# Expert rows scattered back to the tokens inside the expert loop, and constant products on TensorE in the waits around it

### What does this kernel compute?

```python
def _L1_ffn_ref(h, gate_w, gate_b, w1, b1, w2, b2):
    B, L, D = h.shape                      # here 32, 128, 64
    E = gate_w.shape[1]                    # 8 experts
    T = B * L
    C = max(1, math.ceil(CAPACITY_FACTOR * T / E))   # 640
    x = h.reshape(T, D)
    probs = jax.nn.softmax(x @ gate_w + gate_b, axis=-1)
    idx = jnp.argmax(probs, axis=-1)
    prb = jnp.take_along_axis(probs, idx[:, None], axis=1)[:, 0]
    one_hot = jax.nn.one_hot(idx, E, dtype=jnp.float32)
    pos = (jnp.cumsum(one_hot, axis=0) * one_hot).sum(-1).astype(jnp.int32) - 1
    kept = pos < C
    pos_safe = jnp.where(kept, pos, C)
    buf = jnp.zeros((E, C, D), dtype=h.dtype).at[idx, pos_safe].set(x, mode='drop')
    hmid = jax.nn.relu(jnp.einsum('ecd,edf->ecf', buf, w1) + b1[:, None, :])
    ybuf = jnp.einsum('ecf,efd->ecd', hmid, w2) + b2[:, None, :]
    pos_g = jnp.minimum(pos, C - 1)
    y_tok = ybuf[idx, pos_g] * (prb * kept)[:, None]
    y = y_tok.reshape(B, L, D)
    return jnp.nan_to_num(y, nan=0.0, posinf=10000.0, neginf=-10000.0)
...
h = h + _L1_ffn_ref(_layernorm(h, axis=-1), ...)
```

### What does the change do?

Each row that goes to `slots_x` carries its token's number and its probability in two more columns, so the rows are 66 values wide; empty slots hold the number 4096, which lies outside the output. VectorE weights and mends each expert's rows in the expert loop, and GpSimd scatters them from there to `y_rows`, in token order; rows outside are skipped. `y_rows` is zeroed at the start. At the end SyncE loads `y_rows` in eight plain transfers, and VectorE only adds. TensorE multiplies constants (a bf16 identity and the causal mask, 512 columns) into a PSUM bank that is not read: `awake(6)` or `awake(12)` after each step of the last batch's tail, `awake(34)` ahead of the first expert and `awake(6)` behind its transposes.

```diff
+WARM, AWAKE = 34, 6
...
-        slots_x = nc.dram_tensor("slots_x", [SLOTS, D], F32, kind="Internal").ap()
-        slots_y = nc.dram_tensor("slots_y", [SLOTS, D], F32, kind="Internal").ap()
+        slots_x = nc.dram_tensor("slots_x", [SLOTS, D + 2], F32, kind="Internal").ap()
+        y_rows = nc.dram_tensor("y_rows", [NB * P, D], F32, kind="Internal").ap()
...
+            for k in range(4):
+                sp.dma_start(y_rows.rearrange("(a p r) d -> a p r d", a=4, p=P)[k],
+                             empty_rows[:, 0:NB // 4, 0:D]).then_inc(zero_filled, 16)
...
-                    sp.wait_ge(exT_psum, e + 1)
+                    sp.wait_ge(exT_ready, e * 2 + 2)
                     load_x(e + 2, q)
                     sp.wait_ge(eh_ready, e * FC + FC)
                     load_first_map(e + 2, q)
                     sp.wait_ge(ey_ready, e + 1)
-                    store_y(e)
                     load_second_map(e + 2, q)
-            for e in (NE - 2, NE - 1):
-                sp.wait_ge(ey_ready, e + 1)
-                store_y(e)
+            sp.wait_ge(y_scattered, 16 * NE * ETILES)
+            for g in range(YGROUPS):
+                sp.dma_start(y_tok[:, g * YB * D:(g + 1) * YB * D],
+                             y_rows.rearrange("(p b) d -> p (b d)", p=P)[:, g * YB * D:(g + 1) * YB * D]).then_inc(y_loaded[g], 16)
...
-                                        in_=xm[:, 0:D], in_offset=None, bounds_check=SLOTS - 1,
+                                        in_=xm[:, 0:D + 2], in_offset=None, bounds_check=SLOTS - 1,
...
-            pool.wait_ge(ey_stored, 16 * NE)
-            for b in range(NB):
-                pool.indirect_dma_start(out=y_tok[:, b * D:(b + 1) * D], out_offset=None, in_=slots_y,
-                                        in_offset=bass.IndirectOffsetOnAxis(ap=slot_g[:, b:b + 1], axis=0)).then_inc(y_gathered[b // YB], 16)
+            for e in range(NE):
+                pool.wait_ge(ey_ready, e + 1)
+                for j in range(e * ETILES, (e + 1) * ETILES):
+                    pool.indirect_dma_start(out=y_rows, out_offset=bass.IndirectOffsetOnAxis(ap=slot_ids[:, j:j + 1], axis=0),
+                                            in_=ex_y[:, j, :], in_offset=None, bounds_check=NB * P - 1,
+                                            oob_is_err=False).then_inc(y_scattered, 16)
...
+                st.inc(V.tensor_copy(xm[:, D:D + 1], token_id[:, bass.ds(b, 1)]))
                 yield from norm(st, ln_tail, one(hb), 1, one(xm[:, 0:D]), done=xm_ready)
...
-                st.inc(V.tensor_scalar(g4[:, 5:6], g4[:, 4:5], float(CAP), None, ALU.is_le))
...
-                st.inc(V.tensor_scalar(g4[:, 0:1], g4[:, 0:1], g4[:, 1:2], None, ALU.mult))
+                st.inc(V.tensor_scalar(xm[:, D + 1:D + 2], g4[:, 0:1], g4[:, 1:2], None, ALU.mult))
...
-                st.inc(V.tensor_copy(slot_g[:, bass.ds(b, 1)], g4[:, 6:7]))
-                st.inc(V.tensor_tensor(keep[:, bass.ds(b, 1)], g4[:, 0:1], g4[:, 5:6], ALU.mult))
...
+            FIXES = ((ALU.not_equal, None, 0.0), (ALU.is_gt, HUGE, 1e4), (ALU.is_lt, -HUGE, -1e4))
+
+            def copy_xT(e, q):
                 dve.wait_ge(exT_psum, e + 1)
+                own = slice(e * ETILES, (e + 1) * ETILES)
+                V.tensor_copy(slot_ids[:, own], ex_in[:, q, :, D:D + 1].rearrange("p j o -> p (j o)"))
+                V.tensor_copy(slot_probs[:, own], ex_in[:, q, :, D + 1:D + 2].rearrange("p j o -> p (j o)"))
                 V.tensor_copy(ex_T[:, 0:512], psA[0:D, :]).then_inc(exT_ready, 1)
                 V.tensor_copy(ex_T[:, 512:CAP], psD[0:D, 0:CAP - 512]).then_inc(exT_ready, 1)
 
-            def add_bias(e, q):
+            def weigh_y(e, q):
+                st = Steps(dve, dve_last)
+                y = ex_y[:, slice(e * ETILES, (e + 1) * ETILES), :]
+                flat = y.rearrange("p j d -> p (j d)")
                 dve.wait_ge(w2_loaded[q], (e - q) * 16 + 32)
                 dve.wait_ge(ey_psum, e + 1)
...
+                st.seq(V.tensor_tensor(y, (psE, psH)[q][:, 0:ETILES * D].rearrange("p (j d) -> p j d", d=D),
+                                       rows_n(eb2[:, q, :], ETILES), ALU.add))
+                st.seq(V.tensor_tensor(y, y, cast_cols(slot_probs[:, slice(e * ETILES, (e + 1) * ETILES)], D), ALU.mult))
+                for k, (op, x, value) in enumerate(FIXES):
+                    if x is None:
+                        st.seq(V.tensor_tensor(y_bad.bitcast(I32), flat, flat, op))
+                    else:
+                        st.seq(V.tensor_scalar(y_bad.bitcast(I32), flat, x, None, op))
+                    st.seq(V.copy_predicated(flat, y_bad.bitcast(I32), y_fill[:, k, :]))
+                st.restart()
+                V.memset(tick_dve[:, 0:1], 0.0).then_inc(ey_ready, 1)
+
+            for k, (op, x, value) in enumerate(FIXES):
+                V.memset(y_fill[:, k, :], value)
+            copy_xT(0, 0)
+            for e in range(NE - 1):
+                copy_xT(e + 1, (e + 1) % 2)
+                weigh_y(e, e % 2)
+            weigh_y(NE - 1, (NE - 1) % 2)
+
             for g in range(YGROUPS):
-                dve.wait_ge(y_gathered[g], 16 * YB)
+                dve.wait_ge(y_loaded[g], 16)
                 c = slice(g * YB * D, (g + 1) * YB * D)
...
+                V.tensor_tensor(hid[:, c], hid[:, c], y_tok[:, c], ALU.add).then_inc(out_ready, 1)
...
+            def awake(n):
+                for _ in range(n):
+                    T.matmul(psF[:, 0:512], ident_b[:, :], causal[:, :, :].rearrange("p h t -> p (h t)"), start=True, stop=True)
...
             def tail(b):
                 n = b + 1
+                end = AWAKE if isinstance(b, int) and b == NB - 1 else 0
...
                 mm.then_inc(vo_psum, 1)
+                awake(end)
                 yield P1T
...
                 mm.then_inc(kvr_psum, 1)
+                awake(2 * end)
                 yield RO
...
+            awake(WARM)
             transpose_x(0, 0)
+            awake(AWAKE)
```

More of the change, by code:

```diff
@@ L290, in tower @@
         nodeT = [weight[:, 0:2, :].rearrange("p q (n t) -> p (q n) t", t=P), kv_tok]
-        zeros = hid[:, 0:SLOTS * D // P // 4]
+        empty = hid[:, 0:SLOTS * (D + 2) // P // 4]
+        empty_rows = empty.rearrange("p (r d) -> p r d", d=D + 2)
         row_now = sb("row_now", [P, 2, GH * TOPK], I32)
@@ L330, in tower @@
         slot_s = sb("slot_s", [P, 1], I32)
-        slot_g = sb("slot_g", [P, NB], I32)
-        keep = sb("keep", [P, NB])
+        token_id = sb("token_id", [P, NB])
+        slot_ids = sb("slot_ids", [P, NE * ETILES], I32)
+        slot_probs = sb("slot_probs", [P, NE * ETILES])
         lent[0] = 3 * NB * D
@@ L344, in tower @@
         y_tok = memf[:, 0:NB * D]
-        y_bad = memf[:, NB * D:2 * NB * D]
-        y_fill = memf[:, 2 * NB * D:3 * NB * D]
+        y_bad = memf[:, NB * D:NB * D + ETILES * D]
+        y_fill = memf[:, 2 * NB * D:2 * NB * D + 3 * ETILES * D].rearrange("p (k c) -> p k c", k=3)
         psA = ctx.enter_context(nc.psum_tensor("psA", [P, 512], F32))
@@ L424, in tower @@
         eh_psum, eh_ready = sem("eh_psum"), sem("eh_ready")
-        ey_psum, ey_ready, ey_stored = sem("ey_psum"), sem("ey_ready"), sem("ey_stored")
-        y_gathered = [sem(f"y_gathered{g}") for g in range(YGROUPS)]
+        ey_psum, ey_ready, y_scattered = sem("ey_psum"), sem("ey_ready"), sem("y_scattered")
+        y_loaded = [sem(f"y_loaded{g}") for g in range(YGROUPS)]
         dve_last, out_ready, out_stored = sem("dve_last"), sem("out_ready"), sem("out_stored")
@@ L489, in _ @@
             for k in range(4):
-                sp.dma_start(slots_x.rearrange("(a p r) d -> a p (r d)", a=4, p=P)[k], zeros).then_inc(zero_filled, 16)
+                sp.dma_start(slots_x.rearrange("(a p r) d -> a p (r d)", a=4, p=P)[k], empty).then_inc(zero_filled, 16)
+            for k in range(4):
+                sp.dma_start(y_rows.rearrange("(a p r) d -> a p r d", a=4, p=P)[k],
+                             empty_rows[:, 0:NB // 4, 0:D]).then_inc(zero_filled, 16)
             with sp.Fori(1, SROUNDS) as s:
@@ L497, in _ @@
             sp.dma_start(root_table.rearrange("(s p) d -> p s d", p=P), roots[:, :, :]).then_inc(root_stored, 16)
-            sp.wait_ge(zero_filled, 64)
+            sp.wait_ge(zero_filled, 128)
             def load_table(b, a):
@@ L512, in _ @@
             x_rows = slots_x.rearrange("(e j p) d -> e p j d", p=P, j=ETILES)
-            y_rows = slots_y.rearrange("(e j p) d -> e p j d", p=P, j=ETILES)
             w2_rows = t["L1_ffn_w2"].rearrange("e (c p) d -> e p c d", p=P)
@@ L517, in load_x @@
             def load_x(e, q):
-                sp.dma_start(ex_in[:, q, :, 0:D], x_rows[bass.ds(e, 1)].rearrange("a p j d -> (a p) j d")).then_inc(x_loaded[q], 16)
+                sp.dma_start(ex_in[:, q, :, 0:D + 2], x_rows[bass.ds(e, 1)].rearrange("a p j d -> (a p) j d")).then_inc(x_loaded[q], 16)
             def load_first_map(e, q):
@@ L527, in load_second_map @@
```

(28 more changed lines are left out.)

### What did one profiled run look like?

How to read it: one execution, slowest core, us unless ns; L and a number is a source line. 1 busy time by engine, 2 the same in 40 slices (tenths; PEclk the granted TensorE clock), 3 DMA queues, 4 the chain that set the end, 5 groups by cost and what they waited for, 6 DMA issues and landing times.

```text
span 3673.7 us, 74030 instructions
## 1 busy us (share of the span) xinstructions
PE 3156.2 (86%) x21070; PEld 2275.9 (62%) x21419; DVE 3015.5 (82%) x15074; ACT 1909.5 (52%) x4232; POOL 2300.3 (63%) x2411
## 2 busy tenths in 40 slices
PE   5635999999999999999999999999999999999864
PEld 4523666666666666666666666666666666666643
DVE  5757889889888888898889988988888888987423
ACT  1002655655665655565556556655555565665510
POOL 1033776767676776777676777767776777777303
PEclk9998999999999999999999999999999999999855
DMA  4111444444444444444444444444444444444312
GB/s 122 43 29 46 146 128 127 127 129 130 128 129 126 136 127 130 129 130 130 125 127 127 133 126 130 131 125 132 129 131 129 129 128 126 131 131 137 106 24 39
DMA packets 250089, 430.36 MB, mean 117 GB/s; under 512 B 81977, under 2 KB 83172, under 8 KB 248992
## 3 DMA queue, kind: packets, MB, share of 16 engines
q1 hardware_dynamic: 181152, 289.10, 26.0%
q0 software_dynamic: 68608, 137.08, 14.0%
HBM read 421.15 MB, written 5.24 MB: 116 GB/s over the span
## 4 chain that ended last, share of the span: by engine, by line
DVE 56%; PE 27%; issue 7%; POOL 5%; ACT 4%; DMA 1%; DVEq 0%; SPq 0%; POOLq 0%; ACTq 0%
DVE early L965 10%; PE psD L1699 8%; PE psF L1691 5%; POOL mem L646 4%; ACT prob L1290 2%; DVE topi L926 2%; DVE topi L910 2%; DVE mem L945 2%; DVE prob L852 2%; PE psB L1498 2%; DVE mem L940 2%; DVE top L920 2%; PE psF L1693 2%; DVE sim L914 2%; DVE top L904 1%
## 5 line engine op out<-in xcount | busy, mean ns | idle before, releaser
L646 POOL DMA_INDIRECT mem<-in_kv_table,row_now x2048 | 2146.3, 1048 | 676.3 <-issue 598.8
L1699 PE MATMUL psD<-mem,weight 128*128 128x128 f32 x8192 | 1157.0, 286 | 18.5 <-ACT weight L1361 16.8
L1699 PEld LDWEIGHTS psD<-mem,weight 128*128 128x128 f32 x8192 | 1056.2, 197 | 163.7 <-issue 51.2
L1361 ACT ACTIVATE weight<-psF 128x512 f32<-128x512 f32 x1024 | 620.3, 606 | 877.9 <-PE psF L1693 874.5
L1691 PE MATMUL psF<-mem,pick 128*128 128x512 bf16 x2729 | 779.9, 387 | 20.7 <-ACT weight L1361 4.4
L965 DVE SCALAR_TENSOR_TENSOR early<-mem,w_now,early 128x128 f32<-128x128 f32 x1920 | 667.6, 348 | 46.4
L1693 PE MATMUL psF<-mem,forbid_b 128*128 128x512 bf16 x1021 | 392.6, 384 | 1.7
L1691 PEld LDWEIGHTS psF<-mem,pick 128*128 128x128 bf16 x3072 | 304.7, 100 | 140.5 <-issue 9.3
L1354 ACT ACTIVATE mem<-psA,lowest 128x512 bf16<-128x512 f32 x512 | 354.9, 693 | 2.9 <-PE psH L1682 2.2
L1354 ACT ACTIVATE mem<-psH,lowest 128x512 bf16<-128x512 f32 x512 | 351.4, 686 | 0.0
L614 POOL TENSOR_TENSOR tick_pool<-ones 128x1 f32<-128x1 f32 x188 | 45.0, 239 | 329.4 <-DVE row_now L1053 229.2
(11 more groups left out here) (389 smaller groups left out, 5378.1 us busy)
## 6 DMA issues: line engine op xcount, KB each, us to landing
mem<-in_kv_dense SPq DMA_DIRECT2D x1024, 256.0 KB
mem<-in_kv_table,row_now POOLq DMA_INDIRECT x2048
mem<-in_L_tok_leaf_ids SPq DMA_DIRECT2D x4, 2048.0 KB, 10.5
mem<-in_L_tok_op_ids SPq DMA_DIRECT2D x4, 896.0 KB, 9.6
slots_x<-hid SPq DMA_DIRECT2D x4, 320.0 KB, 4.2
ex_in<-slots_x SPq DMA_DIRECT2D x8, 160.0 KB, 2.8
slots_y<-mem SPq DMA_DIRECT2D x8, 160.0 KB, 2.2
mem<-in_L_ffn_w SPq DMA_DIRECT2D x16, 64.0 KB, 2.1
```

Source lines behind the costliest of these rows:

```text
L646: pool.indirect_dma_start(out=got[:, h, k, :], out_offset=None, in_=t["kv_table"], in_offset=bass.IndirectOffsetOnAxis(ap=row_now[:, q, c: ...
L1361: A.activation(weight[:, a % RING, :], score_banks[a % 2], ACT.Exp).then_inc(weighed, 1)
L1699: mm = T.matmul(psD[:, head(h)], weight[:, a % RING, head(h)], table[:, a % SLOTS_T, h, :], start=(a == 0 and h == 0), stop=(a == TILES - ...
```

### How long did it take before?

| | |
|---|---|
| time before, median of 3 runs | 3674.01 us (3672.84 to 3678.53) |
| profiled execution | 3675.39 us, its span 3673.7 us |
| busy: PE, DVE, POOL, ACT | 86%, 82%, 63%, 52% |
| last dense tiles of the batches end | about 3471 us |
| last tail and gate, to the scatter's issue | 3471 to 3532 us |
| eight experts | 3537 to 3620 us |
| gather, weighting, addition, store | 3622.6 to 3673.7 us |

### What happened to the run time?

Run time went down by 1.4%.

The changed kernel took 3621.86 us (median of 4, 3613.16 to 3632.72) against 3674.44 us before (median of 4); the ratio is 0.9857, 95% interval 0.9826 to 0.9887. The forecast was 3616 us, range 3600 to 3648. The profiled execution is the slowest of the four, 3632.72 us with a span of 3631.0 us, so the two traces stand 42.7 us apart and not 52.6.

What follows compares the result with a forecast made beforehand. With the clock raised and held, GpSimd was to bound the expert stage: first rows at 3548 us plus 53 us of scatters, 3601, plus a 13 us close, 3614, and a little loss, 3616 us; range 3600 to 3648.

Steps and rivals of the forecast that it cites:

- the 40 scatters take 53 us and bound the stage: Expert stage after the last batch: 40 scatters of 1.33 us on GpSimd, 53 us, beside the experts, set its pace.
- the clock rises and holds (3616 us): Experts: constant products raise TensorE's clock and it holds, an expert takes about 5 us, GpSimd bounds the stage; 3616 us.
- stays at 0.50 or falls back (3648 us, 4 in 10): Experts: TensorE's clock stays at 0.50 or falls back, last expert ends near 3624; total 3648 us, chance 4 in 10.
- that case's price of 4 us for them: If the clock stays at 0.50 or falls back, the constant products cost some 4 us.
- an expert takes TensorE 5 us at full clock: Experts: about 5 us of TensorE each if the products raise the clock and it holds, below GpSimd's 6.7 us.
- the eight passes on VectorE take 4.5 us: Expert loop: eight passes of 320 columns per expert, about 4.5 us on VectorE, estimated from 448 ns for 256 columns.
- the first rows are ready at 3548 us: First expert's finished rows: second map over at 3549.25 before, 5 us less, plus 4.5 us of passes; about 3548 us.
- the products cost "a little", 2 us, in the tail when the clock rises: Last batch's tail: the constant products hold it up with a little loss, taking the forecast from 3614 to 3616 us.
- the close, behind the last scatter, takes 13 us: End of the kernel: three landings of some 2 us and 16 issues of 0.39 us, about 13 us.
- The way to the other side, batches that grow by 2 us each: Rows of 264 bytes and the copy ahead of the norm lengthen 32 batches by 2 us each: 3680 us; slower 0.02.

### Why the prediction came close, and where its steps missed

The main cause of the gain is the end of the kernel, where two things that stood one behind the other, the experts and the row traffic behind them, now overlap, on a faster TensorE. From the last scatter of rows to the experts until the end it was 141.6 us before and is 85.2 us after. With the row traffic moved beside the experts and no constant products the kernel took 3640.04 us against 3672.43 us, 32.4 us less. With the products alone, the gathers still behind the experts, it took 3647.26 us, 25.2 us less. With the row traffic moved and only the 40 products around the start of the first expert it took 3620.99 us. The whole change gains 52.6 us (3674.44 to 3621.86).

- *That the 40 scatters take 53 us and bound the stage:* right. In the profiled execution they start over 54.4 us, 0.98 us and an issue of 0.30 us each for the most part, with one wait of 2.68 us ahead of the last expert's rows. Without products, at clock 0.50, GpSimd waited 3.89 us between experts instead, and TensorE was full: that is the 18 us between 3640 and 3622. Since GpSimd takes over as the bound, the two parts do not add up: the stretch from the last scatter into `slots_x` to the end became 30.8 us shorter with the move alone, 32.4 us with the products alone, and 56.4 us, not 63.2, with both.
- *That the clock rises and holds (3616 us), or stays at 0.50 or falls back (3648 us, 4 in 10), with mixtures in between:* it was a mixture. The clock rose to 1.00 ahead of the experts and fell to 0.50 while they ran, at about 3592 us, 40 us after the last product. By then GpSimd was about 4 us behind with finished rows, so the two slow experts cost only the one wait of 2.68 us, and not the 32 us by which the two cases differ. That the fall came so late is luck as far as the forecast goes, which had no term for its moment. In none of the three traces with products did the clock stay at 0.50, so that case's price of 4 us for them is not shown.
- *That an expert takes TensorE 5 us at full clock:* too low. It is 5.75 us: 0.28 us of it is a wait for ScalarE's eviction ahead of the second map, and the rest is in matmuls that take a little more than half of their time at half clock (the second map 2.34 us between starts, for 4.35). From the third expert on, TensorE also waits 0.5 to 1.6 us for the next expert's rows, and the first maps stand 5.8 to 6.3 us apart while the clock holds: SyncE issues its loads in order and stands until VectorE's mending is done (signal at 3562.68 us, load of rows at 3563.95, TensorE waits for them until 3567.48). With the products alone, where nothing is mended in the loop, all eight stand 5.74 to 5.75 us apart. It cost nothing while the clock held, as GpSimd needs 6.7 us per expert.
- *That the eight passes on VectorE take 4.5 us:* 4.2 us, from the bias at 3558.52 us to the signal at 3562.68.
- *That the first rows are ready at 3548 us:* 3562.68 in the profiled execution. The term from the last scatter into `slots_x` to there was nearly right, 16.9 us measured for 15.9. What stood ahead of it moved: the batches of this execution ended 9.7 us later, and the tail took 4 us more.
- *That the products cost "a little", 2 us, in the tail when the clock rises:* undersized. The tail took 65.4 us with them, in two kernels, and 61.1 to 61.5 us without, in three. The clock wavered between 0.50 and 1.00 there, and 11.2 us of products stood on the chain of waits ahead of the tail's own short steps. Leaving them out of the tail and keeping those around the start of the first expert gave 3620.99 us, no different in the median from the whole change; there the 34 products ahead of the first expert raised the clock in time.
- *That the close, behind the last scatter, takes 13 us:* 13.1 us, but made up otherwise. The forecast's terms, three landings of 2 us and 16 issues of 0.39 us, add up to 12.2 us. Measured were two landings of 2.1 and 2.5 us and 16 issues that took 8.4 us, with the third landing behind the issues. That the sum agrees is in part luck.
- *The way to the other side, batches that grow by 2 us each:* it did not come. The last dense result was scaled at 3470.6 and 3476.3 us in two kernels with the old batches, and at 3465.7, 3468.6 and 3480.4 us in three with the new ones. These differ by up to 15 us from kernel to kernel with no side to them, where 32 batches of 2 us would have made 64.

The forecast of 3616 us missed the median by 6 us. Two costs on the path of the profiled execution were too small in it: the tail's, 4 us for 2, and the wait for the last, slow experts, 2.68 us, which its case of a clock that holds has at nothing. The batches' end alone differs by more than that between executions, so how much of the 6 us is theirs is not shown.

What stays open is why executions with products spread over 14 to 20 us, and those without over 5 to 9 us. It isn't the tail's products alone, since without them the spread was 20 us. A clock that falls at another moment would do it. The mean granted clock of the executions fits in part: with the whole change it was 0.970 and 0.969 at 3613 and 3617 us, 0.964 and 0.966 at 3626 and 3633 us, and without the tail's products it went down in order from 0.965 at 3610 us to 0.961 at 3630 us. With the products alone only the slowest execution (0.960, the others 0.962 to 0.964) stands out. Where in an execution the clock fell is seen in one trace of each kernel only.

### What carries over to other kernels?

A stage that gathers and mends results after the last producer can scatter them from the producer's loop instead; here the longer of the two then set the end, and the scattering engine was the bound to size. What the loop takes on can hold back other work in it: here the mending held back the loads of the next rows. A stage in which TensorE is full at half clock is worth a look at the granted clock: constant products in the waits ahead of it gave 25 us here with the gathers behind the experts, and 40 of them around the start of the first expert gave 19 us (3640.04 to 3620.99) with the row traffic moved. In a chain of short dependent steps the same products stand in the way of what they should help, here by 4 us.

### What did the runs show of the hardware?

TensorE, busy for 20.00 of 20 us with f32 maps, stayed at granted clock 0.50, the lower of its two levels (1.2 and 2.4 GHz), for the 83 us of experts before, and again with the row traffic moved and no products. With 34 bf16 products of 512 columns ahead of the first expert, and none in the tail, the same maps ran at 1.00 from the first on.

It fell to 0.50 again while the experts ran: in the two kernels with the row traffic moved 40 us after the last product, and with the products alone 43 us after it (3592 us against 3548.5). TensorE had been busy for most of that time, 34.6 of 40 us with none in the tail and 38.06 of 40 us with the products alone. But each time it had just stood idle, for 1.55 us with the whole change, 1.96 us without the tail's products and 0.98 us with the products alone, its longest gap since the products. Gap and time since the products go together in all three, so which of them brought the clock down is not shown.

The Trainium skill, page "TensorE: Matmul & The Clock Gate", section "Part 1: The HAM clock gate", says that the default state is throttled and that activity releases the throttle. The rise after the products agrees with it; the experts' 20.00 of 20 us at 0.50 do not, and here the measurement decides.
